# The last chunk's state products moved from GpSimd to VectorE in a chunked selective scan

**Profiler page.** The page is one execution under the profiler, slowest core; times in us unless marked ns, Lnnn a source line. Parts: engine busy times, 40 slices in busy tenths (PEclk is TensorE's granted clock), DMA queues, the critical chain, the costliest instruction groups (busy, mean ns, idle before and its releaser), DMA issues.

```text
span 699.1 us, 11941 instructions
## 1 busy us (share of the span) xinstructions
PE 584.3 (84%) x4384; PEld 527.8 (75%) x4384; DVE 505.3 (72%) x1033; ACT 376.7 (54%) x747; POOL 430.0 (62%) x390
## 2 busy tenths in 40 slices
PE   0574899798989997999899989998999888945637
PEld 0453888697879987998899879987998777845526
DVE  3655655389769986998599859994899578846733
ACT  3423424655576567656675567556754564445311
POOL 0150221378858875887678777777877667938940
PEclk9975799799999999999899999999999999976958
DMA  8600000231113121311041103120412042122300
GB/s 311 223 1 0 1 1 1 46 108 67 27 36 119 61 61 41 114 61 63 20 130 57 63 22 125 51 71 3 135 48 74 5 124 88 46 70 84 91 15 15
DMA packets 26924, 46.84 MB, mean 67 GB/s; under 512 B 2800, under 2 KB 9456, under 8 KB 26736
## 3 DMA queue, kind: packets, MB, share of 16 engines
q1 hardware_dynamic: 26864, 46.05, 20.4%
HBM read 43.68 MB, written 2.36 MB: 66 GB/s over the span
## 4 chain that ended last, share of the span: by engine, by line
PE 65%; DVE 11%; POOL 9%; ACT 7%; issue 5%; DMA 3%; SPq 1%; POOLq 0%; DVEq 0%; ACTq 0%
PE bank L302 31%; PE bank L354 15%; PE bank L506 6%; PE bank L417 4%; POOL hbuf L991 3%; POOL hbuf L979 3%; PE bank L320 3%; PE bank L444 2%; DVE n_stats L716 2%; DVE hbuf L907 2%; DMA raw_w<-w_dram 2%; ACT gated L744 1%; POOL n_rstd L936 1%; DVE xr L784 1%; PE bank L453 1%
## 5 line engine op out<-in xcount | busy, mean ns | idle before, releaser
L907 DVE TENSOR_TENSOR_SCAN hbuf<-bank,hstate,hbuf 128x256 f32<-128x256 f32 x256 | 177.4, 735 | 44.4 <-ACT bank L646 41.3
L979 POOL TENSOR_TENSOR hbuf<-du,b_rep 128x1024 f32<-128x1024 f32 x64 | 151.9, 2380 | 45.5 <-PE bank L506 39.3
L991 POOL TENSOR_TENSOR hbuf<-hbuf,c_rep 128x1024 f32<-128x1024 f32 x64 | 152.1, 2377 | 5.2
L646 ACT ACTIVATE bank<-delta,a_neg 128x256 f32<-128x256 f32 x256 | 111.6, 469 | 73.7 <-DVE hbuf L907 73.3
L302 PE MATMUL bank<-in_f_hi,gu_hi 128*128 128x256 f32 x384 | 109.5, 312 | 6.7 <-DVE hid L774 5.3
L302 PE MATMUL bank<-in_f_lo,gu_hi 128*128 128x256 f32 x384 | 99.7, 287 | 0.0
L936 POOL TENSOR_TENSOR n_rstd<-n_var,cst 128x2 f32<-128x2 f32 (+1 forms) x40 | 31.2, 779 | 108.8 <-DVE n_var L721 81.7
L354 PE MATMUL bank<-dn_int,hid 128*128 128x256 f32 x384 | 89.6, 381 | 1.5 <-issue 1.5
L564 ACT ACTIVATE hid<-bank,gate_half 128x256 f32<-128x256 f32 x96 | 45.3, 471 | 82.0 <-PE bank L302 80.0
L506 PE MATMUL bank<-cst,hbuf 128*128 128x128 f32 x512 | 77.2, 301 | 10.9 <-POOL hbuf L991 10.9
L302 PEld LDWEIGHTS bank<-in_f_hi,gu_hi 128*128 128x128 f32 x384 | 74.9, 195 | 13.5 <-DVE hid L774 6.1
(11 more groups left out here) (156 smaller groups left out, 1293.0 us busy)
## 6 DMA issues: line engine op xcount, KB each, us to landing
c_rep<-bc_dram SPq DMA_DIRECT2D x64, 256.0 KB, 3.7
b_rep<-bc_dram SPq DMA_DIRECT2D x64, 256.0 KB, 3.4
xr<-x_dram SPq DMA_DIRECT2D x8, 256.0 KB, 5.9
out_dram<-xr SPq DMA_DIRECT2D x8, 256.0 KB, 2.3
raw_w<-w_dram SPq DMA_DIRECT2D x2, 768.0 KB, 11.7
raw_gu<-w_gu_dram SPq DMA_DIRECT2D x2, 768.0 KB, 12.8
raw_qkvg<-w_qkvg_dram SPq DMA_DIRECT2D x2, 512.0 KB, 7.4
cst<-consts_dram SPq DMA_DIRECT2D x1, 1024.0 KB, 9.8
```

The lines of the kernel that those rows point to most:

```text
L646: nc.scalar.activation(banks[6][:, ft * T:(ft + 1) * T], delta[:, c % 2, ft, :], ACT.Exp, scale=a_neg[:, k:k + 1]).then_inc(decay_made, 1)
L907: nc.vector.tensor_tensor_scan(h, banks[6][:, ft * T:(ft + 1) * T], h, hstate[:, n, ft:ft + 1], ALU.mult, ALU.add).then_inc(scanned, 1)
L979: nc.gpsimd.tensor_tensor(hbuf[:, g % 3], du[:].unsqueeze(1).to_broadcast([P, 2, FT, T]), b_rep[:, g % RING].unsqueeze(2).to_broadcast([P, ...
L991: nc.gpsimd.tensor_tensor(h, h, c_rep[:, g % RING].unsqueeze(2).to_broadcast([P, 2, FT, T]), ALU.mult).then_inc(outs_made, 1)
```

**Starting point.**

| what | value |
|---|---|
| median of 3 runs | 700.78 us (699.95 to 702.27) |
| the profiled execution: time, span | 700.93 us, 699.1 us |
| busy over the span: PE, DVE, ACT, POOL | 84%, 72%, 54%, 62% |
| from 636.0 to 672.6 us (36.60 us): DVE, ACT, POOL busy | 25.04, 14.59, 31.67 us |
| from 672.6 us to the end: PE, DVE, ACT, POOL busy | 16.94, 8.62, 4.53, 1.06 us of 26.50 |
| one load of `c_rep`, issue to landing, median | 3.7 us |

**Reference program.**

```python
dA = jnp.exp(delta[..., None] * A[None, None])
dBu = (delta * u)[..., None] * B[:, :, None, :]
def step(h, inp):
    dA_t, dBu_t, C_t = inp
    h = dA_t * h + dBu_t
    y_t = jnp.einsum('bdn,bn->bd', h, C_t)
    return (h, y_t)
...
return y + u * D[None, None, :]
```

**Change tried.** In chunk 7 alone the products with C are made by VectorE, each right behind the scan of its pair's second state, and counted on a semaphore of their own; GpSimd keeps them in chunks 0 to 6. The copy of the last column into `hstate` is left out in chunk 7, where nothing reads it. TensorE and the loads of C wait on the new count in that chunk. Two waits for prepared weights are added for chunk 0.

```diff
         def pe_keys(pe, c):
             pe.wait_ge(n1.done["lo"], c + 1)
+            if c == 0:
+                pe.wait_ge(weight_lo, 2)
...
         def pe_collect(pe, c, sp):
             g = SP * c + sp
-            pe.wait_ge(outs_made, g + 1)
+            if c < CHUNKS - 1:
+                pe.wait_ge(outs_made, g + 1)
+            else:
+                pe.wait_ge(last_outs_made, sp + 1)
...
+        def dve_collect(dve, c, sp):
+            if c == CHUNKS - 1:
+                g = SP * c + sp
+                dve.wait_ge(scanned, 4 * (g + 1))
+                dve.wait_ge(c_loaded[g % RING], 16 * (g // RING + 1))
+                h = hbuf[:, g % 3]
+                nc.vector.tensor_tensor(h, h, c_rep[:, g % RING].unsqueeze(2).to_broadcast([P, 2, FT, T]),
+                                        ALU.mult).then_inc(last_outs_made, 1)
...
         def pool_collect(pool, c, sp):
...
+            if c < CHUNKS - 1:
...
         def sp_load_c(sp, c, n):
             g = SP * c + n
-            after(sp, outs_made, g - RING + 1)
+            if g - RING < SP * (CHUNKS - 1):
+                after(sp, outs_made, g - RING + 1)
+            else:
+                sp.wait_ge(last_outs_made, g - RING + 1 - SP * (CHUNKS - 1))
...
             dve_scan(dve, i - 4, 1)
+            dve_collect(dve, i - 4, 0)
             dve_keys_values(dve, i - 2, 0)
             dve_gate(dve, i - 3, f1, 4)
             dve_norm_split(dve, i - 5, n5)
...
             dve_scan(dve, i - 4, 3)
+            dve_collect(dve, i - 4, 1)
             dve_gate(dve, i - 5, f3, 0)
             dve_keys_values(dve, i - 2, 1)
             dve_up(dve, i - 5, f3, 0)
...
             dve_scan(dve, i - 4, 5)
+            dve_collect(dve, i - 4, 2)
...
             dve_gate(dve, i - 5, f3, 2)
             dve_up(dve, i - 5, f3, 2)
             dve_gate(dve, i - 5, f3, 3)
             dve_scan(dve, i - 4, 6)
...
             dve_scan(dve, i - 4, 7)
+            dve_collect(dve, i - 4, 3)
             dve_up(dve, i - 5, f3, 4)
             dve_gate(dve, i - 5, f3, 5)
             dve_up(dve, i - 5, f3, 5)
...
             dve_scan(dve, i - 4, 9)
+            dve_collect(dve, i - 4, 4)
...
             dve_scan(dve, i - 4, 11)
+            dve_collect(dve, i - 4, 5)
...
             dve_ffn_end(dve, i - 5, f3)
             dve_scan(dve, i - 4, 12)
...
             dve_scan(dve, i - 4, 13)
+            dve_collect(dve, i - 4, 6)
...
             dve_scan(dve, i - 4, 15)
+            dve_collect(dve, i - 4, 7)
```

More of the change, by code:

```diff
@@ L291, in program @@
             sem("decay_made"), sem("dbu_made"), sem("scanned"), sem("saved"), sem("outs_made"), sem("y_summed"))
+        last_outs_made = sem("last_outs_made")
         def products(acc, sta, mov, start, stop, skip=False):
@@ L910, in dve_scan_back @@
         @per_chunk
+        def dve_collect(dve, c, sp):
[6 more added lines that the diff above has]
+                                        ALU.mult).then_inc(last_outs_made, 1)
+        @per_chunk
         def dve_scan_back(dve, c):
@@ L984, in pool_collect @@
         def pool_collect(pool, c, sp):
[L985 to L992, removed]
+            if c < CHUNKS - 1:
+                g = SP * c + sp
+                pool.wait_ge(scanned, 4 * (g + 1))
+                h = hbuf[:, g % 3]
+                nc.gpsimd.tensor_copy(hstate[:, 2 * sp:2 * sp + 2, :], h[:, :, :, T - 1]).then_inc(saved, 1)
+                pool.wait_ge(saved, g + 1)
+                pool.wait_ge(c_loaded[g % RING], 16 * (g // RING + 1))
+                nc.gpsimd.tensor_tensor(h, h, c_rep[:, g % RING].unsqueeze(2).to_broadcast([P, 2, FT, T]),
+                                        ALU.mult).then_inc(outs_made, 1)
         def sp_inputs(sp):
```

**Predicted.** The prediction took the last chunk to be bound by ScalarE and VectorE alternating on one decay bank. Products 6.1 us plus load wait 0.6, less tail 1.4, made 5.3 us slower: 706.0 us, 8 in 10 between 703.6 and 708.5.

**Outcome.** Run time went up by 0.72%.

The changed kernel takes 704.81 us (702.15 to 707.85, 12 runs) against 700.93 us (696.19 to 702.27, 12 runs) for the kernel before on the same chip: a ratio of 1.0072, 95% interval 1.0051 to 1.0092. On 700.93 us that is 5.0 us slower, between 3.6 and 6.4; the two medians themselves lie 3.9 us apart.

What follows compares the result with a forecast made beforehand.

Steps and rivals of the forecast that it cites:

- What sets the pace: Last chunk: one decay bank makes ScalarE and VectorE take turns, a state every 2.40 us; GpSimd's products hide behind this.
- The tail: Behind the last scan, one VectorE product replaces GpSimd's copy and product, which ended 2.68 us behind it; gain 1.4 us.
- The seven products in the gaps: Between the last chunk's scans, seven products delay VectorE: 0.5 us in empty gaps, more where work stands, 6.1 us in all.
- The load of C behind the store: Loads of C for the last two pairs, issued behind chunk 6's store, make the seventh product wait some 0.6 us.
- The other side: Gate steps slide into idle gaps, products delay no scan, only the tail's gain remains: 699.4 us; no chance of its own.

**Why the prediction was right, and where its sum was off.**

The main cause: the scans of the last chunk run on a loop of VectorE and ScalarE that set the pace, and seven of the eight moved products stand inside it, on VectorE, between one state's scans and the next state's. With all eight there the stretch from the first scan to the last product took 45.96 us, 5.60 more than before; with the seven back on GpSimd and only the last on VectorE it took 38.93 us, so the seven cost 7.03 us and the eighth gives 1.43 back.

- **What sets the pace: right, by a thin margin.** The prediction said that one PSUM bank of decays makes ScalarE and VectorE take turns at 2.40 us a state, and that GpSimd's products hide behind it. (Fifteen such steps and a last scan end at 669.55 us, not at its 669.63; the trace has 669.84.) Before, every idle time of VectorE ahead of a scan had ended on a decay, and with GpSimd relieved of all eight products the gaps that received none stayed at 2.38 to 2.40 us. But with products on GpSimd and the decays in two banks, the stretch fell by 3.25 us only, from 40.36 to 37.11, and VectorE then waited up to 2.19 us for GpSimd's drives, a pair every 4.86 to 4.87 us. The chain of waits before named GpSimd, whose loop took 4.87 us a pair against 4.81 of the other; but it had started ahead. Its last drive, below, was done at 665.34 us, 0.71 us before the scans that needed it, and it then idled 2.01 us for the last scan, time that the chain puts down as "issue". With only the last product on VectorE, the gaps were the same, and over the last eight states the chain named scans and decays in turn.

```profile
662.99 2.35 POOL L979 TENSOR_TENSOR hbuf<-du,b_rep 128x1024 f32<-128x1024 f32 x1
...
669.90 0.19 POOL L988 COPY hstate<-hbuf 128x4 f32<-128x4 f32 x1 [2.01 <-DVE hbuf L907]
```

- **The tail: right.** A product on VectorE in place of a copy and a product on GpSimd was to give 1.4 us. The last product ended 1.26 us behind the last scan, 2.68 before: 1.42 us.
- **The seven products in the gaps: right in kind, 0.7 us too large.** The prediction charged 6.1 us, at 1.25 us a product. Without the two waits below the gaps grew by 5.4 us (7.07 less 1.05 and 0.63). The next instruction starts 0.09 us before a product's end (a product from 648.72 us for 1.23, the gate step at 649.86), so each took 1.14 us of VectorE's order, not 1.25. With products half as long (the second state's left out), four of the gaps shrank by 0.53 to 0.54 us each, the length that the product had lost.
- **The load of C behind the store: right in cause and size, its working incomplete.** Expected were 0.6 us; the seventh product waited 0.68, and its gap grew by 0.63 us more than that of the fifth, which waited for nothing. The figures given for it, about 4 us to landing against 3.8 us to the scan's end, differ by 0.2 us only. In the trace the store's own issue, 0.39 us ahead of the load's 3.82, makes up most of the rest. With the loads put ahead of the store the wait was gone.
- **What the sum lacked: 1.05 us of a product that met GpSimd.** The sixth product took 2.28 us in place of 1.23, since it began while GpSimd's drive of the last pair was under way. With that drive held until the product was made, it took 1.22 us. The prediction took a product's length from a subtraction that ran with GpSimd idle, and gave no term to a meeting. The trace of the kernel before had one: a VectorE subtraction of 128x1536 at 43.83 us took 2.10 us beside a GpSimd multiplication that ran from 40.86 to 44.31, where one of the same size at 61.29 us, with GpSimd idle, took 1.75.
- **Why the total came out near all the same.** 5.3 us were forecast, and the stretch has 5.60: the missing 1.05 us and the 0.7 us too much nearly cancel. That the two errors are of one size is luck. The times say 5.0 us, between 3.6 and 6.4; the median of 704.81 us lies 1.2 us below the forecast 706.0 and inside its range.
- **The other side: did not happen.** The strongest way to a faster kernel was that the gate steps slide into idle gaps and the products delay no scan. But VectorE takes its steps in their written order, and the steps behind a product waited for it: behind state 5 the scans moved from 2.47 to 3.75 us apart.

**What to carry to other kernels.**

Before moving work to an engine with idle time, look at what that idle time is made of: here VectorE had 1.01 us free per state, but between two links of the loop that set the pace, and a step of 1.14 us beside work that already stood in the gap lengthens every turn that gets one. What pays is the part of a move that shortens a tail: in the trace one product moved out of eight gave the whole 1.43 us. Where two loops run side by side at nearly one pace, the chain of waits can name the one that isn't the limit; compare the pace of each before choosing which to relieve.

**What the runs showed of the hardware.**

When VectorE's product and GpSimd's drive (its product of step and input with B, 128x1024, both operands in SBUF) are due together, the second is held until the first is nearly done. In five meetings the drive came first, and the product ended 1.07 to 1.08 us behind the drive's end, wherever in the drive it had begun: 1.08 in the changed kernel; 1.08, 1.08 and 1.07 with two banks of decays; 1.08 with the last drive held back. A product half as long ended 0.54 us behind the drive that it met, as much less as it is shorter alone. Where the product came first it kept its 1.23 us, and in the changed kernel the drive took 2.83 us instead of 2.35. This order too has a constant: in five meetings (one in the changed kernel, two with two banks of decays, two with the last drive held back) the drive ended 2.22 to 2.23 us behind the product's end. The scans are not held: the two that ran from 662.21 us in the changed kernel, with a drive running from 662.29 us, took 1.38 us, and that drive its usual 2.36. The scans read their decays from PSUM, while a product reads both its operands from SBUF.

The Trainium skill, "SBUF — State Buffer", section "Who interferes with whom", says that a VectorE instruction with two SBUF inputs contends with a GpSimd instruction that reads SBUF, and that one with at most one SBUF input, outside the two-port modes, doesn't. By that rule the scans pass and the products don't, and the traces agree: 1.38 us for two scans beside a drive and 1.39 without, 2.28 us for a product and 1.23 without. The same page of the Trainium skill, section "Summary: rules for kernel authors", says that the second to issue fully blocks until the first finishes. The constant 1.07 to 1.08 us behind the drive's end agrees but for about 0.15 us, by which it is shorter than the 1.23 us of a product alone.

Which product meets a drive is a matter of phase, so it comes and goes with other edits: holding one drive freed the sixth product and set 0.49 us on the fifth, and closing up the scans raised the sum from 1.05 to 3.06 us.
